# Moving the second-hop operand, and the buffers that share its space, behind the adjacency parts in SBUF

**Trace summary.** How to read it: one execution, slowest core, us unless ns; L and a number is a source line. 1 busy time by engine, 2 the same in 40 slices (tenths; PEclk the granted TensorE clock), 3 DMA queues, 4 the chain that set the end, 5 groups by cost and what they waited for, 6 DMA issues and landing times. The chain is left out here.

```text
span 1347.1 us, 24699 instructions
## 1 busy us (share of the span) xinstructions
PE 1319.7 (98%) x8453; PEld 1182.5 (88%) x8453; DVE 809.8 (60%) x1584; ACT 419.9 (31%) x882; POOL 86.5 (6%) x156
## 2 busy tenths in 40 slices
PE   5999999999999999999999999999999999999997
PEld 5988888888888888888877888899999999999997
DVE  5743343555555554334456666687777778777774
ACT  6922222355455542222244454312010111101011
POOL 1310000011111110000000000010000000000000
PEclk9999999999999999999999999999999999999999
DMA  5553433565555535343587877540321303123001
GB/s 170 188 188 117 122 119 119 154 196 175 186 192 188 179 123 168 117 123 118 180 191 200 219 205 206 159 152 2 124 95 32 126 0 125 43 82 120 5 32 32
DMA packets 262810, 177.61 MB, mean 132 GB/s; under 512 B 43952, under 2 KB 243536, under 8 KB 261744
## 3 DMA queue, kind: packets, MB, share of 16 engines
q1 hardware_dynamic: 250496, 135.89, 35.5%
q0 software_dynamic: 12272, 41.18, 8.3%
HBM read 126.42 MB, written 42.22 MB: 125 GB/s over the span
## 5 line engine op out<-in xcount | busy, mean ns | idle before, releaser
L977 PE MATMUL ps<-g,wt 128*128 128x129 f32 (+1 forms) x4096 | 461.9, 276 | 0.0
L977 PEld LDWEIGHTS ps<-g,wt 128*128 128x128 f32 x4096 | 460.2, 192 | 1.6 <-issue 0.2
L622 DVE TENSOR_TENSOR a_lo<-a_raw,a_hi 128x512 fp32r<-128x512 f32 x256 | 176.4, 690 | 280.2 <-ACT a_hi L456 279.9
L456 ACT ACTIVATE a_hi<-a_raw 128x512 fp32r<-128x512 f32 x256 | 160.6, 630 | 424.0 <-PE ps L964 409.7
L962 PE MATMUL ps<-u,a_hi 128*128 128x512 f32 x512 | 209.0, 408 | 0.0
L964 PE MATMUL ps<-u,a_lo 128*128 128x512 f32 x512 | 202.5, 395 | 0.0
L963 PE MATMUL ps<-u,a_hi 128*128 128x512 f32 x512 | 201.6, 394 | 0.0
L962 PE MATMUL ps<-z,a_hi 128*128 128x512 f32 x512 | 199.5, 390 | 0.0
L964 PE MATMUL ps<-z,a_lo 128*128 128x512 f32 x512 | 199.2, 389 | 0.0
L963 PE MATMUL ps<-z,a_hi 128*128 128x512 f32 x512 | 199.2, 389 | 0.0
L726 DVE SCALAR_TENSOR_TENSOR wt<-a_raw,rq,mt 128x2048 f32<-128x2048 f32 x64 | 149.4, 2350 | 41.3 <-PE ps L977 41.3
(11 more groups left out here) (77 smaller groups left out, 741.5 us busy)
## 6 DMA issues: line engine op xcount, KB each, us to landing
a_raw<-in_adj SPq DMA_DIRECT2D x256, 256.0 KB, 2.7
xt<-in_x SPq DMA_DIRECT2D x64, 256.0 KB, 3.8
z_scratch<-z_st POOLq DMA_DIRECT2D x64, 256.0 KB, 2.7
zin<-z_scratch SPq DMA_DIRECT2D x64, 256.0 KB, 2.9
g_scratch<-g_st POOLq DMA_DIRECT2D x32, 260.0 KB, 2.4
g<-g_scratch SPq DMA_DIRECT2D x8, 1040.0 KB, 7.6
x_scratch<-xt POOLq DMA_DIRECT2D x32, 256.0 KB, 3.6
x_t<-x_scratch SPq DMA_DIRECT2D x8, 1024.0 KB, 5.0
```

Source lines behind the costliest of these rows:

```text
L456: nc.scalar.activation(a_hi[:, q].rearrange("p k c -> p (k c)"), a_raw[:, q, :], ACT.Copy).then_inc(hi_ready, 1)
L622: nc.vector.tensor_tensor(a_lo[:, q].rearrange("p k c -> p (k c)"), a_raw[:, q, :], a_hi[:, q].rearrange("p k c -> p (k c)").bitcast(F32), ...
L977: last = nc.tensor.matmul(ps[:, t // PER, col:col + GC], wt[:, u, P * t:P * (t + 1)], g[e][:, jj * NW + u, 0:GC], start=opens, stop=True, ...
```

**Starting point.**

| | before |
|---|---|
| median of 3 runs | 1349.03 us (1348.01 to 1349.55) |
| the profiled execution's own time | 1348.83 us |
| its span in the profile | 1347.1 us |
| TensorE matmul busy | 1319.7 us (98%) |
| TensorE weight load busy | 1182.5 us (88%) |
| VectorE busy | 809.8 us (60%) |
| ScalarE busy | 419.9 us (31%) |
| granted TensorE clock | 0.997 |

**Computes.**

```python
h = relu(layernorm(x))
x1 = A^T h;  x2 = 2 A^T x1 - h              # both supports are the same adj
x = x + relu(concat([h, x1, x2, x1, x2]) @ Theta1 + bias)
h = relu(layernorm(x)) @ w
e = leaky_relu(h @ a_src [:, None] + h @ a_dst [None, :], 0.2)
x = x + softmax(where(adj > 0, e, -inf)) @ h
```

**Modification.** The declarations of `u` and of the four buffers that share its space move up, from behind `rden` to right behind `a_lo`. Each of `a_raw`, `a_hi` and `a_lo` takes 8 KB of a partition, and `z` (and `mt` on it) takes 64 KB, so `u` now begins at the offset modulo 2 KB that `z` and the adjacency parts have; before, it came after several buffers whose sizes are no multiples of 2 KB. The four buffers on `u` together take 65,664 bytes, 64 KB and 128 bytes, and all that is declared behind them, from `xt` to `rden`, lies that much further on. Instructions, waits and transfers are the same.

```diff
         a_raw = sb("a_raw", [P, Q, KQ * P])
         a_hi = sb("a_hi", [P, Q, KQ, P], F32R)
         a_lo = sb("a_lo", [P, Q, KQ, P], F32R)
+        with nc.sbuf_tensor("u", [P, 2, NT, W], F32R) as u:
+            u_hi, u_lo = u[:, 0], u[:, 1]
+
+        wt = sb("wt", [P, NW, N])
+        x1_t = sb("x1_t", [P, 2, NT, D])
+        g1 = sb("g1", [P, NT, GE])
+        scaled = sb("scaled", [P, NT, D])
         xt = sb("xt", [P, 4, HB, D])
         h = sb("h", [P, 2, W])
...
         pad = sb("pad_zeros", [DMA, D])
         rden = sb("rden", [P, NT])
-        with nc.sbuf_tensor("u", [P, 2, NT, W], F32R) as u:
-            u_hi, u_lo = u[:, 0], u[:, 1]
-
-        wt = sb("wt", [P, NW, N])
-        x1_t = sb("x1_t", [P, 2, NT, D])
-        g1 = sb("g1", [P, NT, GE])
-        scaled = sb("scaled", [P, NT, D])
         x1 = [x1_t[:, e] for e in range(2)]
```

**Forecast.** TensorE was taken to set the end, busy without a gap in both hops and the attention. The time before, 1349.0 us, less 10.2 us on u's matmuls gave about 1339 us, range 1332 to 1350.

**Outcome.** The edit hardly moved the run time (-0.35%).

| | before | after |
|---|---|---|
| median | 1348.81 us (7 runs, 1347.97 to 1349.55) | 1344.15 us (7 runs, 1343.14 to 1344.89) |
| ratio | | 0.9965, 95% interval 0.9954 to 0.9977 |
| the profiled execution, its span | 1348.83 us, 1347.1 us | 1343.14 us, 1341.5 us |
| attention's first matmul starts at | 876.0 us | 869.8 us |

Faster by 4.7 us; the forecast was 10. The program is the same instruction for instruction on every engine; only addresses differ. In numbers: `z` and the adjacency parts begin 160 bytes past a multiple of 2 KB in both kernels; `u` began exactly on a multiple before and is now 160 bytes past one too.

What follows compares the result with a forecast made beforehand.

Steps and rivals of the forecast that it cites:

- the address of u against the weights: Second hop: u's matmul medians exceed z's 389 ns by 10, 5 and 5 ns, taken to come from u's address.
- Contention in the second hop: Rival: u's excess comes from the busier second hop, so nothing changes; within 0.2% was given 0.22.
- each triple saves 20 ns: 512 triples make 10.2 us: Second hop: if u then costs what z costs, 20 ns per triple over 512 triples saves 10.2 us.
- the matmuls beside a projection: Second hop: u's excess is in its medians, not only in the few matmuls next to a projection; no size given.
- part of the difference of the means to the projections: Second hop: the mean's full difference is larger, but part belongs to interleaved projections, which stay; no size given.
- The attention: Attention: 4,096 matmuls paced by weight loads without a gap, expected unchanged though their weights wt move.
- The strongest rival for a slower end: Attention: wt's weight loads collide with VectorE, 1 ns more on each of 4,096, no u gain: 1353 us; slower 0.10.

**Why the prediction was right in its cause and wrong in its size.**

**The cause was right: the address of u against the weights.** The change saved 4.7 us of 1348.8. The matmuls over u, the operand streamed in the second hop, had medians of 399/394/394 ns, against 389 over z, the operand of the first hop. The forecast read this as due to where u lies, not to the busier work around it. With u alone moved to the offset of the adjacency parts, by 160 bytes of padding and every other buffer in place, the medians fell to 389 ns and the kernel took 1342.3 us instead of 1349.2. With the adjacency parts and all behind them moved 160 bytes away from z in the changed kernel, z's matmuls rose from 389 to 399/392/394 ns without z having moved, u's stayed fast, and the kernel took 1354.0 us instead of the changed kernel's 1344.2. So it is the streamed operand's place relative to the stationary blocks that counts, not its own address. Contention in the second hop is not the cause either: there the other engines work as before, and in long stretches of u's stream each matmul now starts 226 or 227 ns behind the one before, as over z.

**The size was wrong: the step "each triple saves 20 ns: 512 triples make 10.2 us".** A triple is the three matmuls of one block, by high and low parts. The 20 ns were the difference of medians, and they were applied to all 1,536 matmuls. They hold for the 700 that come eleventh or later behind an interruption: from start to start 233.2 ns became 226.7, which saved 4.6 us, what the forecast counts for them. The forecast called the matmuls beside a projection few. But transposes and projections cut u's stream into 76 pieces, and behind each of them the matmuls need about ten starts to reach the even spacing of 226.7 ns. The 684 in second to tenth place went only from 233.6 to 230.5 ns and saved 2.1 us instead of 4.5; the first and the last of each piece together lost 0.5 us where 1 us was counted as gain. That leaves 6.2 us in the trace, where the attention starts at 869.8 us instead of 876.0, and 4.7 and 5.9 us in two sets of timed runs. That the missing part is due to the interruptions is read from the traces: z, whose stream runs in four pieces in all, lost the full 6.6 ns on each of 1,532 matmuls, 10.1 us, when its weights were moved away from it, and its few new starts in the kernel before show the same slow ten starts. No kernel with fewer interruptions was tried.

**The kernel before held the warning.** Its trace has u's stream in 76 pieces, and z's own starts behind an interruption: 36 in second to tenth place, 229.3 ns on average where the later ones took 226.7. An estimate from these rows, 4.3 ns (233.6 less 229.3) on each of 684 matmuls, 6.5 ns (233.2 less 226.7) on each of 700 and nothing on the 152 at the edges, gives 7.5 us instead of 10.2. The forecast did leave part of the difference of the means to the projections. In busy time that difference was 15.2 us (613.1 us over u, 597.9 over z); 6.3 us of it went and 8.9 us stayed.

**The attention was rightly left out.** Its weight loads stayed at 192 ns and its 4,096 matmuls took from 876.0 to 1339.7 us before and from 869.8 to 1333.7 us after, 463.7 and 463.9 us, though its weights, which share u's space, moved with it. The strongest rival for a slower end, a collision of those loads with VectorE, did not show.

**The shift of the other buffers did little.** With them put back to their old offsets the kernel took 1342.65 us, the changed kernel beside it 1342.90, which the times do not resolve. The traces have about 1 us between the two, in the second to tenth matmuls behind an interruption (228.9 ns with the small buffers back, 230.4 without).

**What stays open** is the mechanism. The loads of the next weights run while the operand streams, and their median duration over u and z is 188 ns in every kernel, so they show no delay of their own. The Trainium skill, in TensorE: Matmul & The Clock Gate, Part 2, says: "Loading the next tile's weights doesn't steal SBUF read bandwidth from the running matmul." The kernel with the adjacency parts moved away from z differs from that: 6.6 ns a matmul over z hung on where its weights lie. Which of the two reads waits, and why the spacing needs ten starts to settle, no run shows.

**What to carry to other kernels.**

When one matmul runs at two speeds on two operands, compare the start-to-start spacing far from any other work, and try the offset of the streamed operand against the stationary blocks. A small pad costs only its space, but which one helps has to be tried: here 160 bytes ahead of u were worth 3% of a long matmul stream, and 32 bytes between the weights and the changed kernel's u undid the gain. Size the gain by counting the matmuls at each distance from an interruption, not by a median for all. Declare a streamed operand right behind the buffers of its weights: small buffers of odd sizes between them shift its offset.

**What the runs showed of the hardware.**

At a granted clock of 1.00, the spacing of matmuls of 512 columns with a weight load of 128x128 for each depends on the distance of the two operands' start addresses: 226.7 ns at a distance of 0 modulo 2 KB, 233.4 at 32 bytes, 228.9 at 64, 233.2 at 160 bytes short of it. The two slow distances are odd multiples of 32 bytes, the other two multiples of 64, but four points are no rule, and 64 bytes were not as good as 0. The four blocks of a chunk lie 512 bytes apart and showed the same even spacing, so only the remainder of the distance modulo 512 bytes, or modulo less, counts.

Where the offsets agree, the spacing takes about ten starts behind other, shorter matmuls to become even, over u (230.5 ns for the second to tenth, 226.7 later) as over z (229.3 and 226.7). Where they differ by 32 or 160 bytes, no such settling is seen: 232.9 and 233.4 ns over u at 32 bytes, 233.6 and 233.2 at 160.
